# A fused four-layer kernel: the inverse deviations written by GpSimd at their place of use, and a batch's row statistics moved to its last group

**Profile.** The page is one execution under the profiler, slowest core; times in us unless marked ns, Lnnn a source line. Parts: engine busy times, 40 slices in busy tenths (PEclk is TensorE's granted clock), DMA queues, the critical chain, the costliest instruction groups (busy, mean ns, idle before and its releaser), DMA issues. The chain is left out here.

```text
span 1208.9 us, 23595 instructions
## 1 busy us (share of the span) xinstructions
PE 980.1 (81%) x8771; PEld 799.1 (66%) x8803; DVE 865.8 (72%) x2122; ACT 518.3 (43%) x938; POOL 479.8 (40%) x396
## 2 busy tenths in 40 slices
PE   5999999998898799989898883921499999999910
PEld 4666666776676677767677762920388888888810
DVE  5688888888987788988888864567557656555326
ACT  3333433434575455555555552210144444445314
POOL 1212222222344445555555542100536676665234
PEclk9999999999998899999999995555699999999965
DMA  8100000000000000000000003700334354453255
GB/s 274 37 1 0 0 0 0 0 1 1 1 0 0 1 2 2 2 1 0 0 0 0 0 2 105 236 4 0 124 79 106 69 118 111 110 108 54 26 118 191
DMA packets 51725, 56.97 MB, mean 47 GB/s; under 512 B 11347, under 2 KB 43604, under 8 KB 51668
## 3 DMA queue, kind: packets, MB, share of 16 engines
q1 hardware_dynamic: 37794, 37.97, 9.6%
q0 software_dynamic: 12288, 17.05, 8.4%
q10 hardware_dynamic: 1586, 1.19, 0.3%
HBM read 35.09 MB, written 21.10 MB: 46 GB/s over the span
## 5 line engine op out<-in xcount | busy, mean ns | idle before, releaser
L148 POOL TENSOR_TENSOR ln_rstd<-ln_var,ln_mhalf 128x4 f32<-128x4 f32 x72 | 78.1, 1086 | 304.4 <-DVE ln_var L142 304.4
L1720 POOL DMA_INDIRECT acc_dram<-moe_o,moe_mine x64 | 107.4, 1679 | 111.6 <-ACT moe_o L1766 94.5
L1972 DVE TENSOR_TENSOR moe_h<-bank,moe_gate 128x512 f32<-128x512 f32 x64 | 44.2, 691 | 99.5 <-PE bank L87 99.5
L1100 POOL TENSOR_TENSOR hh_feat<-hh_ex,hh_rtot 128x1024 f32<-128x1024 f32 x32 | 62.0, 1936 | 120.4 <-DVE hh_rtot L1319 120.4
L1711 POOL DMA_INDIRECT moe_got<-z_dram,moe_mine x64 | 71.2, 1112 | 96.8 <-DVE moe_mine L1937 77.6
L85 PE MATMUL bank<-moe_rh,moe_wl 128*128 128x512 f32 x256 | 101.9, 398 | 1.5 <-issue 1.5
L86 PE MATMUL bank<-moe_rl,moe_wh 128*128 128x512 f32 x256 | 100.3, 392 | 0.0
L87 PE MATMUL bank<-moe_rh,moe_wh 128*128 128x512 f32 x256 | 100.2, 392 | 0.0
L1776 ACT ACTIVATE moe_gate<-bank 128x512 f32<-128x512 f32 x64 | 38.3, 598 | 84.5 <-PE bank L87 84.5
L85 PE MATMUL bank<-moe_wh,moe_hl 128*128 128x256 f32 x256 | 72.9, 285 | 0.0
L87 PE MATMUL bank<-moe_wh,moe_hh 128*128 128x256 f32 x256 | 72.4, 283 | 0.0
(11 more groups left out here) (286 smaller groups left out, 3049.0 us busy)
## 6 DMA issues: line engine op xcount, KB each, us to landing
moe_raw<-in_w SPq DMA_DIRECT2D x24, 512.0 KB, 5.1
x<-in_x SPq DMA_DIRECT2D x8, 512.0 KB, 12.0
z_dram<-moe_o SPq DMA_DIRECT2D x8, 512.0 KB, 3.8
acc_dram<-moe_zeros SPq DMA_DIRECT2D x8, 512.0 KB, 4.6
cl_y<-acc_dram SPq DMA_DIRECT2D x8, 512.0 KB, 4.4
out<-cl_y SPq DMA_DIRECT2D x8, 512.0 KB, 3.0
moe_got<-z_dram,moe_mine POOLq DMA_INDIRECT x64, 2.8
acc_dram<-moe_o,moe_mine POOLq DMA_INDIRECT x64, 3.8
```

Of the source, the lines that this page charges most:

```text
L148: pool.tensor_tensor(self.rstd[:, :], self.var[:, :], self.mhalf[:, :], ALU.pow).then_inc(rstd_ready, 1)
L1100: pool.tensor_tensor(feat[:, par, :].rearrange("p (h e) -> p h e", e=HD), ex[:, :, :, :].rearrange("p h s e -> p (h s) e"), rtot[:, :, :]. ...
L1720: pool.indirect_dma_start(s.acc_dram, rows_of(e, j), o[:, j, :], None, compute_op=ALU.add)\
L1972: nc.vector.tensor_tensor(h[:, q % 2, :], bank[4 + q % 2][:, :], gate[:, q % 2, :], ALU.mult)\
```

**Timings so far.**

| | before |
|---|---|
| time, median of 3 | 1209.4 us (1209.14 to 1209.53) |
| the profiled execution | 1210.68 us, span 1208.9 us |
| busy: TensorE / VectorE / ScalarE / GpSimd | 980.1 / 865.8 / 518.3 / 479.8 us |
| 520 to 560 us, in the stage of the change: TensorE / VectorE / ScalarE / GpSimd | 35.03 / 34.67 / 21.43 / 21.44 us of 40 |
| granted TensorE clock in that stretch | 0.97 |

**Reference program.**

```python
def _feature_map(z, W, b):
    p = jnp.einsum('bhtd,ed->bhte', z, W) + b
    return jnp.concatenate([jax.nn.softmax(p, axis=-1), jax.nn.softmax(-p, axis=-1)], axis=-1)
qkv = (x @ w_qkv.T).reshape(b, t, 3, h, hd)        # x: the normalised rows
...
q = _feature_map(q, wq_map, bq_map)
k = _feature_map(k, wk_map, bk_map)
k_prefix = jnp.cumsum(k, axis=2)
kv_prefix = jnp.cumsum(jnp.einsum('bhtf,bhtd->bhtfd', k, v), axis=2)
numer = jnp.einsum('bhtf,bhtfd->bhtd', q, kv_prefix)
denom = jnp.maximum(jnp.einsum('bhtf,bhtf->bht', q, k_prefix)[..., None], 1e-06)
y = jnp.transpose(numer / denom, (0, 2, 1, 3)).reshape(b, t, dim)
return y @ w_out.T
```

**Patch.** GpSimd's power operation writes `hh_rs` itself (`row_root`), after waits for the last reads of the old values (`p_ready`, `v_ready` of the batch's fourth tile); the copy `hold_rstd` and its semaphore are gone. `whole_stats` for the next rows stands in the last group of a batch, behind the fourth `front_tile`, and once ahead of the first body, where it stood in the first group of the batch after.

```diff
--- before.py
+++ after.py
@@ -717,7 +717,7 @@
         with pool.Fori(1, B - 2) as b:
             body(b)
         s.hh.fill_pool(pool)
-        s.norm.ahead_root(pool, s, 2)
+        s.hh.row_root(pool, s.ahead_var, 2)
         body(B - 2, last=True)
         pool.wait_ge(zT_done, KC * B)
         s.hh.open_pool(pool)
@@ -1055,7 +1055,7 @@
 
     w_in, W_IN = early.loaded, early.LOADED
     fill, row_step, rows_ready, comp_done = sem("fill"), sem("row_step"), sem("rows_ready"), sem("comp_done")
-    fvar_ready, frstd_ready, rs_ready = sem("fvar_ready"), sem("frstd_ready"), sem("rs_ready")
+    fvar_ready, rs_ready = sem("fvar_ready"), sem("rs_ready")
     rvar_ready, rrstd_ready, shift_ready = sem("rvar_ready"), sem("rrstd_ready"), sem("shift_ready")
     z_ready = sem("z_ready")
     xT_done, xT_high, xT_low = sem("xT_done"), sem("xT_high"), sem("xT_low")
@@ -1074,6 +1074,11 @@
     ST = TT - 1
 
     out_program = HedgehogProgram()
+
+    def row_root(pool, var_ready, at):
+
+        pool.wait_ge(var_ready, at)
+        pool.tensor_tensor(rs[:, :], nm.var[:, :], nm.mhalf[:, :], ALU.pow).then_inc(rs_ready, 1)
 
     def open_pool(pool):
         pool.tensor_copy(z[:, :], batch_of(x, 0)).then_inc(z_ready, 1)
@@ -1132,9 +1137,9 @@
                 if t == 0 and not (first or second):
                     rest_add(b - 2)
                 if t == 1 and not last:
-                    pool.wait_ge(fvar_ready, b + 1)
-                    pool.wait_ge(rs_ready, b + 1)
-                    nm.root(pool, frstd_ready)
+                    pool.wait_ge(p_ready, TT * b + TT)
+                    pool.wait_ge(v_ready, TT * b + TT)
+                    row_root(pool, fvar_ready, b + 1)
                 if t == 2 and not first:
                     root_shift(b - 1)
 
@@ -1250,9 +1255,6 @@
         act.wait_ge(x_ready, B - 1)
         norm_o(B - 1, range(TT))
 
-    def hold_rstd():
-        nc.vector.tensor_copy(rs[:, :], nm.rstd[:, :]).then_inc(rs_ready, 1)
-
     def low(dve, m, k, from_, high, at, ready):
 
         dve.wait_ge(high, at)
@@ -1273,8 +1275,6 @@
         nc.vector.tensor_copy(bias_wide[:, :, :, :], bias[:, :, :, :].to_broadcast([P, 2, HEADS, HD])).then_inc(row_step, 1)
 
     def open_vector(dve):
-        dve.wait_ge(s.ahead_rstd, s.aheads)
-        hold_rstd()
         low_xT(dve, 0, b_xT)
         for k in range(KC):
             low(dve, wqk, k, b_wqk[k][:, :], w_high, k + 1, w_low)
@@ -1337,9 +1337,6 @@
                     low_yT(g - 2)
                 if not (last and t >= TT - 2):
                     if t == 2:
-                        dve.wait_ge(v_ready, g + 2)
-                        dve.wait_ge(frstd_ready, b + 1)
-                        hold_rstd()
                         dve.wait_ge(rs_ready, b + 2)
                     dve.wait_ge(arg_ready, 2 * g + 4)
                     project(g + 2, (t + 2) % TT)
@@ -1349,12 +1346,12 @@
                                             causal[:, :, :].to_broadcast([P, FC, P]), ALU.mult).then_inc(even_ready, 1)
                 if not (first and t == 0):
                     divide(g - 1)
-                if t == 0 and not last:
-                    nm.whole_stats(nc, steps, fvar_ready)
                 if t == 1 and not last:
                     low_xT(dve, b + 1, (b_p, b_v))
                 if not (near or last):
                     front_tile(b + 2, t)
+                    if t == TT - 1:
+                        nm.whole_stats(nc, steps, fvar_ready)
                 if not (first and t < 2):
                     rest_tile(g - 2, (t - 2) % TT)
                 if t < ST:
@@ -1550,6 +1548,7 @@
         out(NG - 1)
 
     pr = out_program
+    pr.row_root = row_root
     pr.open_pool, pr.fill_pool, pr.gpsimd = open_pool, fill_pool, gpsimd
     pr.open_scalar, pr.scalar = lambda act: move_xT(act, 0, b_xT), scalar
     pr.rows_vector, pr.open_vector, pr.vector = rows_vector, open_vector, vector
```

**Predicted.** In the hedgehog stage VectorE was taken as fullest engine, with TensorE waiting for it at two places. Gains of 11.9, 11 and 2.6 us, less 1 to 3, gave 22 to 24, taken as 22: 1187.4 us, range 1180 to 1199.

**Effect.** Run time went down by 2.3%.

| | before | after |
|---|---|---|
| time, median | 1209.47 us (4 runs, 1209.14 to 1211.2) | 1182.24 us (4 runs, 1180.78 to 1182.85) |
| ratio to before, 95% interval | | 0.977, 0.9753 to 0.9787 |
| profiled execution, span | 1210.68, 1208.9 us | 1180.78, 1179.0 us |
| busy TensorE / VectorE / ScalarE / GpSimd | 980.1 / 865.8 / 518.3 / 479.8 us | 973.4 / 841.4 / 518.6 / 479.9 us |
| first to last start of the projection hh_p | 403.80 to 701.93 = 298.1 us | 401.98 to 673.83 = 271.8 us |

A forecast was written before the change was run, and what follows sets the result against it.

The forecast's parts named there:

- The third group: Copy filling hh_rs, held until GpSimd's hh_feat ends: projection up to 2.07 us sooner, 1.7 us counted, seven batches, 11.9 us.
- The first group with GpSimd's addition: ln_cv ends with GpSimd's addition to x; TensorE's 2.26 us wait for hh_yT_low falls away: 2.2 us, five batches, 11 us.
- The two batches without the addition: First group in two batches lacking GpSimd's addition to x: about 1.3 us gained each, 2.6 us.
- The added operations in the last group: Seven statistics operations before hh_tot, about 1 us: hh_tot about 0.5 us late, mostly absorbed in the next projection's wait.
- The deductions: Less 1 to 3 us for the added group and the opening, and a little for surfacing waits on TensorE: 22 us.
- The way to a slower kernel: Seven operations meet a GpSimd operation in the last group, freed time surfaces as waits: about 1214 us; slower 0.03.

**Why the prediction came out as it did.**

The main cause of the gain of 27.2 us (1209.47 to 1182.24 us) is that two small VectorE operations no longer stand beside a running GpSimd operation. That alone is worth about 22 us, and another 4.6 us came because, with the waits that they caused, four short stretches of half TensorE clock went too. A copy of 128x4 numbers took 1.84 us and ended when GpSimd's feature multiplication ended; an addition of 128x4 numbers took 2.35 us and ended when GpSimd's addition to x ended. With the copy left on VectorE but moved a few instructions up, to where GpSimd idles, it took 0.16 us and the kernel 1196.5 us, nearly as good as with GpSimd writing the values (1193.1 us); the ranges of the two overlap. With the statistics put back into the first group but ahead of GpSimd's addition, the kernel kept its whole gain (1182.1 us). So it is neither who writes the inverse deviations nor which group has the statistics that counts, but the neighbour on GpSimd.

The Trainium skill, "SBUF — State Buffer", section "Who interferes with whom", says that a VectorE operation with two inputs in SBUF contends with a GpSimd operation that reads SBUF, that a copy can do so in a two-port mode, and that an operation with at most one SBUF input outside those modes does not. The traces agree for the addition with its two SBUF inputs, which was held (2.35 us), and for the row statistics with their one input, which were not: in the changed kernel, beside GpSimd's power operation, they took the 0.42 us they take elsewhere. The copy was held as well (1.84 us); which mode it ran in no trace shows. VectorE's and GpSimd's timelines of the changed kernel:

```profile
509.10 0.42 DVE L126 BATCH_NORM_STATS2 ln_stats<-x 128x6 f32 x1
```

```profile
509.04 1.01 POOL L148 TENSOR_TENSOR ln_rstd<-ln_var,ln_mhalf 128x4 f32<-128x4 f32 x1
```

Point by point:

- The third group: forecast was 1.7 us in seven batches, 11.9 us, as the projection would start 2.07 us sooner but GpSimd's subtraction behind it could not start before the feature multiplication ends. Right in its mechanism. The step from second to third projection shrank by 1.76 us in the middle batches and by 11.9 us over the seven. At full clock the copy's share of a batch is 1.54 us: against the kernel in which only the statistics were moved (11.87 and 9.30 us for the two steps, 9.81 and 9.82 in the changed one) the projection starts 2.06 us sooner, and 0.52 us of that is lost again in the next step. So the equal sums are in part luck.
- The first group with GpSimd's addition: forecast 2.2 us in each of five batches. The step shrank by 2.5 us in four and 2.1 us in one; 0.3 us of that is given back in the next step, as the run with the statistics put back beside GpSimd's addition shows (9.51 us there against 9.81), and at full clock 2.18 us a batch are left. Right.
- The two batches without the addition: forecast 1.3 us each, measured 0.10 and 0.41 us. Over-sized. The 0.10 us are blurred by a stretch of half clock that the changed kernel has in that step (0.50 from 421 to 423 us); in two kernels without one there, the step took 7.95 us with the statistics back beside GpSimd's operations and 7.16 us with them ahead of the sum, 0.79 us less.
- The added operations in the last group: forecast 1 us of work, mostly absorbed. Right. They took 1 us and the wait of 0.52 us for ScalarE behind them vanished; the step in which they stand did not grow.
- The deductions: "less 1 to 3 us for the added group and the opening", and a little for waits that surface, made 22 us of the 25.5 us that the two places came to. No loss of that size shows in the steps. But the terms before them were too large by as much. From the first to the last projection of the stage the kernel with only the writing moved to GpSimd (1193.1 us) took 281.55 us, the one with only the statistics moved and the copy kept in its place (1197.4 us) 282.26 us, 1.12 us of them one slow stretch, and the one with both out of GpSimd's way, the statistics ahead of the sum (1182.1 us), 270.31 us. At full clock the statistics are thus worth 11.24 us (forecast 13.6) and the copy 10.83 us (forecast 11.9), together 22.1 us. That the deductions led to just this is luck.
- The term that the forecast left out is the clock. It counted TensorE's waits, but not what followed on them: behind TensorE's 2.12 us wait in the third group its granted clock fell, to 0.60 on average over the next four groups of matmuls, and these took 4.32 instead of 2.84 us. That happened in four batches of the trace before. There the two steps behind the third projection together took 18.59 to 18.73 us; in the kernel with only the statistics moved, where the same wait stood but the clock held, they took 17.48 to 17.56 us. The difference is 1.10 to 1.17 us in each, 4.6 us in the four. With them the 22.1 us make 26.7, near the 27.2 measured.
- The way to a slower kernel, the moved operations meeting a GpSimd operation in the last group: did not come about. The longest of the 72 executions of the addition in the changed kernel took 165 ns.

What stays open is how the low clock comes about. The counts, one trace for each kernel: in the loop's batches in which TensorE waited over 2 us in both the first and the third group (only in the kernel before) the clock fell in four of four. With one wait of 1.92 us or more and the other gone or under 1.6 us it fell in two batches of 17: in none of five with only the writing moved to GpSimd, in one of five with the copy moved up, in one of five with only the statistics moved, in none of two in the kernel before (its second batch, with 2.19 us in the third group alone, and its seventh, with 1.93 us in the first group and 1.58 us in the third). That reads as if two waits close together did it, but it is not shown: the four batches repeat each other within 0.1 us, so they count for little more than one case. And the fall did not keep its distance from the wait. Windows of 0.1 us around it in the four batches:

```profile
518.50:518.60 0.10, 0.10 (x14) 0.10 (x7) 0.10 (x2) 0.00 (x0) 0.10 (x1) 0.80 0.00 0
559.50:559.60 0.10, 0.10 (x8) 0.00 (x0) 0.10 (x1) 0.00 (x0) 0.10 (x1) 0.60 0.00 0
600.40:600.50 0.10, 0.10 (x8) 0.10 (x11) 0.00 (x0) 0.00 (x0) 0.07 (x1) 0.91 0.00 0
641.40:641.50 0.10, 0.10 (x15) 0.10 (x6) 0.00 (x0) 0.00 (x0) 0.06 (x1) 0.70 0.00 0
```

The waits ended at 517.89, 558.62, 599.29 and 640.00 us, so the clock fell 0.7, 0.9, 1.2 and 1.4 us behind them. The rival is that it matters when a wait falls, and not how many there are; no run moved a wait in time alone, so neither is tested.

**What to carry to other kernels.**

Where a small VectorE operation lasts many times its usual duration, look at GpSimd's timeline: if the two end together, move either of them by a few instructions before moving the work to another engine. Read the same line's shortest, median and longest duration side by side; a few numbers that take 0.16 us in one place and 2.35 us in another are not slow by themselves. And price a wait of TensorE by the matmuls behind it as well, since their durations show whether the clock was lost with the wait.

**What the runs showed that was not expected.**

TensorE's clock fell behind waits of only about 2.2 us (2.12 us in the kernel before, granted clock 0.60 over the next 4.3 us, with 0.50 in its middle; 2.20 us in the run with the statistics moved alone, 0.68 over 4.7 us; 2.26 us in the run with the copy moved up, 0.69 over 5.5 us), and the same waits in other batches left it at 1.00. A removed wait can therefore return more than its length in one batch and no more than its length in the next.
